# Attention and FFN on eight cores: transposing the probabilities of two heads with one DMA, and AV one step later

**Trace summary.** How to read it: one execution, slowest core, us unless ns; L and a number is a source line. 1 busy time by engine, 2 the same in 40 slices (tenths; PEclk the granted TensorE clock), 3 DMA queues, 4 the chain that set the end, 5 groups by cost and what they waited for, 6 DMA issues and landing times.

```text
span 2363.2 us, 29141 instructions; the slowest of 8 cores (2332.8 to 2363.2 us)
## 1 busy us (share of the span) xinstructions
PE 2124.9 (90%) x10120; PEld 960.9 (41%) x10120; DVE 875.8 (37%) x2090; ACT 442.9 (19%) x698; POOL 419.3 (18%) x434
## 2 busy tenths in 40 slices
PE   4799999998898989998887169999999899999997
PEld 1344444443343434444433024444444454444443
DVE  0230032003676767777666162121213522211224
ACT  0001000002444555555444140000000000000003
POOL 2000100025343433444434000000000000000000
PEclk8899999999998999999989589999999999999999
DMA  9971995315788899888887974444433213344426
GB/s 150 153 125 27 152 167 100 52 21 93 121 129 118 139 142 151 139 134 152 148 119 121 185 135 94 85 86 85 80 72 73 42 32 73 73 78 80 80 54 285
DMA packets 348815, 256.83 MB, mean 109 GB/s; under 512 B 306552, under 2 KB 308224, under 8 KB 347648
## 3 DMA queue, kind: packets, MB, share of 16 engines
q0 software_dynamic: 44128, 162.61, 39.4%
q1 hardware_dynamic: 304544, 92.34, 21.7%
HBM read 325.24 MB, written 16.78 MB: 145 GB/s over the span
## 4 chain that ended last, share of the span: by engine, by line
PE 79%; DMA 9%; SPq 5%; issue 2%; DVE 2%; ACT 1%; another core or an unknown queue 1%; POOL 0%; DVEq 0%; ACTq 0%; POOLq 0%
PE PS L361 19%; PE PS L319 19%; PE PS L253 13%; PE PS L234 9%; PE PS L239 9%; DMA RX<-RX 8%; SPq L723 5%; PE PS L280 4%; PE PS L267 2%; PE PS L268 2%; DMA RX<-wk_l 2%; ACT RX L432 1%; DVE RX L483 1%; PE PS L370 1%
## 5 line engine op out<-in xcount | busy, mean ns | idle before, releaser
L253 PE MATMUL PS<-RX 128*128 128x512 bf16 x2048 | 491.5, 386 | 1.5 <-ACT KVD L406 1.1
L361 PE MATMUL PS<-RX,KVD 128*128 128x512 bf16 x2048 | 452.5, 379 | 0.0
L319 PE MATMUL PS<-RX,KVD 128*128 128x512 bf16 x2048 | 443.2, 379 | 0.9 <-ACT KVD L419 0.9
L432 ACT ACTIVATE RX<-PS,rowmin 128x1152 bf16<-128x1152 f32 x256 | 312.3, 1220 | 410.2 <-DVE rowmin L508 225.1
L522 DVE TENSOR_TENSOR RX<-PS,RX 128x512 bf16<-128x512 f32 x128 | 88.6, 692 | 665.3 <-PE PS L370 333.6
L319 PEld LDWEIGHTS PS<-RX,KVD 128*128 128x128 bf16 x2048 | 200.0, 98 | 241.8 <-issue 1.8
L361 PEld LDWEIGHTS PS<-RX,KVD 128*128 128x128 bf16 x2048 | 199.4, 98 | 240.7
L253 PEld LDWEIGHTS PS<-RX 128*128 128x128 bf16 x2048 | 199.0, 100 | 241.0 <-issue 22.2
L508 DVE CUSTOM_DVE_ANT_0 PS<-PS,MISC,me 128x896 f32<-128x896 f32 x256 | 294.6, 1151 | 0.9 <-issue 0.6
L234 PE MATMUL PS<-RX 128*128 128x512 bf16 x1024 | 237.2, 396 | 48.0 <-DMA RX<-x_g 29.0
L501 DVE CUSTOM_DVE_ANT_0 PS<-PS,MISC 128x256 f32<-128x256 f32 x256 | 110.5, 432 | 331.4 <-PE PS L269 329.6
(11 more groups left out here) (65 smaller groups left out, 1038.3 us busy)
## 6 DMA issues: line engine op xcount, KB each, us to landing
RX<-wq_l POOLq DMA_DIRECT2D x32, 1024.0 KB, 10.0
RX<-wo_r POOLq DMA_DIRECT2D x32, 1024.0 KB, 14.5
RX<-W_r POOLq DMA_DIRECT2D x32, 1024.0 KB, 14.9
RX<-wk_l POOLq DMA_DIRECT2D x16, 1024.0 KB, 42.5
RX<-x_g POOLq DMA_DIRECT2D x16, 1024.0 KB, 25.2
RX<-wv_r POOLq DMA_DIRECT2D x16, 1024.0 KB, 10.1
y<-RX SPq DMA_DIRECT2D x8, 2048.0 KB, 6.3
RX<-x_t POOLq DMA_DIRECT2D x8, 1024.0 KB, 45.3
```

Source lines behind the costliest of these rows:

```text
L253: mm = t.matmul(bank(q_bank(n)), piece(piece_of(("wq", m)), 128, kc * 128), RX[:, x0:x0 + 512], start=(kc == 0), stop=(kc == DC - 1))
L319: mm = t.matmul(bank(n % 4), d_of(c, tl), RX[:, w0 + c * 512:w0 + (c + 1) * 512], start=(c == 0), stop=(c == DC - 1))
L361: t.matmul(bank(n % 4), d_of(c, tl), RX[:, w0 + c * 512:w0 + (c + 1) * 512], start=(c == 0), stop=False)
L432: a.activation(p_buf(i), PS[:, bs * 512:bs * 512 + KW], AF.Exp, scale=-1.0, bias=rowmin[:, g:g + 1], accum_out=sums[:, g:g + 1]).then_inc( ...
```

**Old kernel.**

- median of 3 runs: 2369.66 us (2360.11 to 2371.89)
- the profiled execution: 2364.86 us; span of its slowest core 2363.2 us
- spans of the 8 cores: 2332.8 to 2363.2 us, mean granted TensorE clock 0.957 to 0.966
- attention loop, by the first and last transposes: 562.6 to 1404.9 us
- busy over the span: PE 90%, DVE 37%, ACT 19%, POOL 18%
- DMA queue 1 (transposes and the output): 304544 packets, 92.34 MB, 21.7% of 16 engines
- DMA queue 0 (loads): 44128 packets, 162.61 MB, 39.4% of 16 engines
- 560 to 1260 us, five stretches of 140 us: PE busy 118.9, 125.2, 128.3, 132.6, 120.6 us; DMA share 0.74, 0.87, 0.87, 0.86, 0.83

**Computes.**

```
# x: (2, 4096, 4096); 32 query heads, 8 key/value heads, head size 128, window 1024
q, k, v = rope(x @ wq), rope(x @ wk), x @ wv
scores  = q . k * 128**-0.5, masked to (j <= i) & (j > i - 1024)
attn    = softmax(scores)
x = layernorm(x + (attn @ v) @ wo)
x = layernorm(x + x @ W.T + b + lora(x))     # lora: a rank of 8, 16, 32 or 64 chosen per token
```

**Patch.** One DMA transposes the probabilities of two neighbouring heads: 128 x 2304 in place of two of 128 x 1152. Its output is contiguous in each partition, laid out by head and then by key tile, where a head's nine tiles were 512 columns apart before. AV reads its four heads through a view with a stride. The semaphore is one for a pair, so the exponential of either head waits for the pair of the unit before. The first third of a unit's AV, which ended the step of head 3 one unit later, now runs in the step of head 0 two units later, the other thirds one step later as well; the Q projection is divided 7, 7, 7, 11 in place of 7, 7, 11, 7, and ScalarE's copy of the AV result moves by one head.

```diff
--- before.py
+++ after.py
@@ -178,6 +178,10 @@
             o = 11 * PC + 6144 + (i % 4) * KW
             return RX[:, o:o + KW]
 
+        def p_pair(pair):
+            o = 11 * PC + 6144 + 2 * pair * KW
+            return RX[:, o:o + 2 * KW]
+
         def pt_buf(u):
             o = 11 * PC + 6144 + 4 * KW + (u % 2) * 9 * 512
             return RX[:, o:o + 9 * 512]
@@ -199,7 +203,7 @@
         s_kv, s_kmul, s_kr, s_ve = sem("kv_job"), sem("k_muls"), sem("k_rotated"), sem("v_copied")
         s_q, s_qev, s_qmul, s_qrot = sem("q_piece"), sem("q_copied"), sem("q_muls"), sem("q_rotated")
         s_sc, s_me, s_mm, s_exp = sem("scores"), sem("edge_min"), sem("row_min"), sem("exped")
-        s_rcp, s_pn, s_pt = sem("sum_rcp"), sem("p_scaled"), [sem("p_transposed%d" % i) for i in range(G)]
+        s_rcp, s_pn, s_pt = sem("sum_rcp"), sem("p_scaled"), [sem("p_transposed%d" % i) for i in range(G // 2)]
         s_avm, s_av = sem("av_done"), sem("av_copied")
         s_wo, s_f = sem("wo_job"), sem("ffn_job")
         s_z, s_st = sem("z_added"), sem("z_stats")
@@ -272,12 +276,13 @@
             def av(u, j0):
                 hk, sg = divmod(u, NT)
                 if j0 == 0:
-                    for g in range(G):
-                        t.wait_ge(s_pt[g], 16 * (u + 1))
+                    for pair in range(G // 2):
+                        t.wait_ge(s_pt[pair], 16 * (u + 1))
                     if u >= 1:
                         t.wait_ge(s_av, u)
                 for j in range(j0, j0 + 3):
-                    mm = t.matmul(bank(7), v_of(hk, sg + j), pt_buf(u)[:, j * 512:(j + 1) * 512],
+                    mm = t.matmul(bank(7), v_of(hk, sg + j), pt_buf(u).rearrange(
+                        "p (g j q) -> p j g q", g=G, q=128)[:, j, :, :],
                                   start=(j == 0), stop=(j == 8))
                 if j0 == 6:
                     mm.then_inc(s_avm, 1)
@@ -295,15 +300,11 @@
                 u, g = divmod(i, G)
                 n = u + QLEAD
                 scores(i)
-                if g == 0 and u >= 2:
-                    av(u - 2, 3)
-                if g == 1 and u >= 2:
-                    av(u - 2, 6)
+                if g < 3 and u >= 2:
+                    av(u - 2, 3 * g)
                 if n < 64:
-                    q_mm(n, (0, 7, 14, 25)[g], (7, 14, 25, 32)[g])
-                if g == 3 and u >= 1:
-                    av(u - 1, 0)
-            for j in (3, 6):
+                    q_mm(n, 7 * g, (7, 14, 21, 32)[g])
+            for j in (0, 3, 6):
                 av(NU - 2, j)
             for j in (0, 3, 6):
                 av(NU - 1, j)
@@ -428,10 +429,10 @@
                     q_copy(u + QLEAD)
                 a.wait_ge(s_mm, i + 1)
                 if u >= 1:
-                    a.wait_ge(s_pt[g], 16 * u)
+                    a.wait_ge(s_pt[g // 2], 16 * u)
                 a.activation(p_buf(i), PS[:, bs * 512:bs * 512 + KW], AF.Exp, scale=-1.0,
                              bias=rowmin[:, g:g + 1], accum_out=sums[:, g:g + 1]).then_inc(s_exp, 1)
-                if g == 1 and u >= 2:
+                if g == 2 and u >= 2:
                     av_copy(u - 2)
             av_copy(NU - 2)
             av_copy(NU - 1)
@@ -714,13 +715,14 @@
         def sync_program(s):
             s.dma_start(out=c_thr[:, :], in_=thr).then_inc(s_gc, 16)
             s.dma_start(out=c_gb[:, :], in_=gb_b).then_inc(s_gc, 16)
-            for i in range(NS):
-                u, g = divmod(i, G)
-                s.wait_ge(s_pn, i + 1)
-                if g == 0 and u >= 2:
-                    s.wait_ge(s_avm, u - 1)
-                dst = pt_buf(u).rearrange("p (j g q) -> p j g q", g=G, q=128)[:, :, g, :]
-                s.dma_start_transpose(out=dst, in_=p_buf(i)).then_inc(s_pt[g], 16)
+            for u in range(NU):
+                for pair in range(G // 2):
+                    i = u * G + 2 * pair
+                    s.wait_ge(s_pn, i + 2)
+                    if pair == 0 and u >= 2:
+                        s.wait_ge(s_avm, u - 1)
+                    dst = pt_buf(u)[:, 2 * pair * KW:2 * (pair + 1) * KW].rearrange("p (j q) -> p j q", q=128)
+                    s.dma_start_transpose(out=dst, in_=p_pair(pair)).then_inc(s_pt[pair], 16)
             for tl in range(NT):
                 s.wait_ge(s_lo, NT + tl + 1)
                 s.wait_ge(s_la, tl + 1)
```

**Forecast.** In the attention loop TensorE nearly sets the pace, 10.8 us a unit, with the loss in late transposes. 2369.7 us plus 32 us (0.5 us by 64 units), stall effects cancelling, gave about 2400 us, range 2315 to 2455.

**Outcome.** Run time went up by 2.0%.

The changed kernel is slower by 2.0%: the ratio to the kernel before is 1.0198, 95% interval 1.0156 to 1.024. Its executions lie at 2407.8 to 2418.5 us, those of before at 2359.2 to 2371.9 us. In some executions of every kernel one die shows a lower clock and the time is some per cent longer; these are left out of all times and ratios here.

A forecast was written before the change was run, and what follows sets the result against it.

The forecast's parts named there:

- The forecast that coupling two heads leaves 4.1 us for a landing of 4.6 to 5.3 us: Attention loop: from head 1's scaling to the next unit's head 0 exponential is 4.1 us; a pair lands in 4.6 to 5.3.
- The size of the term, 0.5 us late in each of 64 units: Attention loop: pairs land 0.5 to 1.2 us late per unit; taken at 0.5 us by 64 units, 32 us slower.
- The assumption that in the stalls losses and gains cancel: In stalls, head 0's lost 3.6 us slack cancels against AV's smaller wait, with no more DMA work to drain; no net term.
- The gain given to the later AV, that AV's own wait becomes smaller and helps to cancel the stalls: AV matmuls, which waited 57.8 us for transposes, get a head step more, 2.65 us, so their wait becomes smaller.
- The strongest counter-case, that two-head transposes relieve the DMA engines: DMA queue drains sooner beside weight loads; a third of 239 us of waits goes, about 2300 us; faster by over 0.5%: 0.31.

**Why the prediction was right, and where its steps were off.**

The prediction was slower, 2400 us (2315 to 2455), where the kernel before takes about 2365: the direction and the size held. The measured ratio 1.0198 times 2364.9 is 2412 us. That the wait for both heads of a pair costs time was foreseen rightly; that the sum came so near is in part luck: the term that makes it up, 0.5 us a unit for the longer landing of a pair, was wrong in two ways that offset each other, and shorter landings with the same wait cost as much.

**The main cause.** The exponential of a head may overwrite its buffer only when both heads of its pair have been transposed. This closes a ring: exponential of the first head, exponential and scaling of the second, transpose, next exponential. Four kernels show it, all with the later AV and the new layout. With single transposes and a wait for the own head alone the time is 1.0074 of before, and with only the wait made common to two heads 1.022. With the DMA pairs and the common wait it is 1.0198, and with a third pair buffer, so that the wait looks one pair further back, 1.0054, though its pairs landed after 5.7 us, no sooner than the 5.2 us of the changed kernel. (To make room, that kernel also left out the load of the sine table, before the loop, and rotated the queries by the cosine table twice; its loop began when that of the changed kernel did, 564.9 against 565.5 us.) The wait is worth 1.4 to 1.5%, some 34 us of the 47, whether the transposes are single or in pairs.

**The forecast that coupling two heads leaves 4.1 us for a landing of 4.6 to 5.3 us.** Right: a pair lands in 5.2 us by the median, 4.5 us at best, and the exponential waited 93 times for 366.8 us, where it had waited 31 times for 180.9. But only the first pair of a unit was looked at. In the changed kernel the second is tighter: its waits are 61 of the 93 and 208 of the 367 us, by the exponentials in the trace (heads 0 and 2; heads 1 and 3 never wait). ScalarE's two copies stand between its heads, and its scaling takes longer (heads 2 and 3: 1.11 and 1.05 us, heads 0 and 1: 0.52 us, from 560 to 1260 us), when GpSimd rotates queries at that moment: at 904.50 us a scaling took 1.29 us beside a GpSimd multiplication that had begun at 904.32. The Trainium skill, "SBUF — State Buffer", section "SBUF: two separate sides", has VectorE in its 2-port modes and GpSimd share a port pair that one holds for a whole instruction while the other blocks. The trace agrees: the GpSimd instruction ends at 904.32 + 1.15 = 905.47 us, and the scaling, 0.52 us alone, ends only at 904.50 + 1.29 = 905.79. The scaling of a head went from 655 to 772 ns on average over 256 heads. This comes with the later AV and not with the pairs: with pairs and AV put back where it was, the scaling took 660 ns, and the first pair of a unit had the larger waits, 250 of 415 us.

**The size of the term, 0.5 us late in each of 64 units.** Mis-sized, in two ways that offset each other, and that is luck. The median unit grew by 1.8 us (11.2 to 13.0), not 0.5. On the other side, the long stalls beside weight loads shrank: the longest of the first 57 units was 24.4 us before and 16.2 us after. Over those 57 units the sum grew by 25 us (720.5 to 745.8), with 11 us more behind them, where a single wait for a transpose took 55.0 us and the longest before had taken 29.0.

**The assumption that in the stalls losses and gains cancel.** This step failed as a statement of its own. With single transposes and the common wait, the median unit stayed at 11.3 us and the loss sat in the long units: 11 of the first 57 took over 15 us, up to 25.1, each beside a weight load, where 5 had with the wait for the own head. With pairs the loss is spread over most units. The two kernels could not be told apart in time (1.022 and 1.0198, intervals overlapping), so merging two DMAs into one showed neither gain nor loss, once the wait is common. The forecast had blamed the longer landing for all of its 32 us; 3.3 us landings with the same wait cost as much.

**The gain given to the later AV, that AV's own wait becomes smaller and helps to cancel the stalls.** The wait went, the gain did not come. AV's waits fell from 57.8 to 3.4 us with the later AV alone, but the exponential's waits for transposes rose from 180.9 to 217.8 us, and TensorE's waits for exponentials ahead of the scores from 104.0 to 162.9 us: the wait moved to the next consumer in the same ring. Later AV alone took 2369.7 and 2370.2 us, 0.3% more than before; with the new layout and single transposes it took 1.0074 of before, the layout alone 1.0007; pairs took 1.0159 with AV where it was and 1.0198 with it later. So the later AV costs some 0.3 to 0.7%, but only the 1.0074 is clear of the noise. Why it costs rather than being neutral was not settled. One lead is VectorE's scaling: 634 to 660 ns on average in the kernels with AV where it was, 691 to 772 ns in all with the later AV.

**The strongest counter-case, that two-head transposes relieve the DMA engines.** The gain, which was to lead to about 2300 us, did not come. Queue 1's share did fall from 21.7% to 19.5% of the span, 513 to 469 us of engine time (21.7% of 2363.2, 19.5% of 2406.2). But the merge alone does not explain it: the same pairs with a third pair buffer took 21.9%, and single transposes with the common wait 20.7%. And no time came of it: those singles and the pairs of the changed kernel were equally slow. The Trainium skill, "DMA: Bandwidth & Descriptors", section "Issuing engines are not separate DMA queues", says that DMAs of several issuing engines interleave on the same 16 engines. The trace agrees: with single transposes and the common wait, both queues moved data between 783 and 799 us, and the five transposes in issue there landed in 8.1 us by the median instead of 3.3.

**What to carry to other kernels.**

Before two transfers are merged, ask who waits for their source buffers: the first half's buffer is now freed by the second half's completion. Follow that ring with its own durations (producer, processing of the second item, issue to landing) against the period, for every group of the ring and not only the first; if the slack is negative, a buffer more is what gives the time back, here 1.4 of the 2.0%. A consumer moved later because it waits may gain nothing where another consumer of the same late event stands behind it, as here.

**What the runs showed of the hardware.**

In these kernels a long stall costs clock as well as its own time. In the run with single transposes and the common wait, around the unit held up until 801.29 us:

```profile
780.00:792.00 12.00, 8.41 (x42) 3.69 (x40) 6.39 (x19) 4.63 (x9) 3.56 (x5) 1.00 1.20 184
792.00:801.00 9.00, 6.07 (x22) 2.21 (x19) 4.86 (x11) 0.90 (x2) 4.53 (x4) 0.81 1.18 117
801.00:805.00 4.00, 2.25 (x7) 0.91 (x8) 1.08 (x5) 2.52 (x4) 0.00 (x0) 0.69 0.51 114
805.00:809.00 4.00, 4.00 (x19) 1.78 (x18) 2.28 (x7) 1.80 (x3) 0.00 (x0) 0.88 0.41 78
809.00:813.00 4.00, 4.00 (x22) 1.88 (x21) 3.15 (x7) 1.80 (x3) 1.94 (x2) 1.00 0.48 74
```

The columns are busy time of TensorE, its weight loads, VectorE, ScalarE and GpSimd, then the granted clock, the DMA share (the time that packets took, which can overlap) and GB/s. TensorE stood idle twice, from 787.3 to 790.9 and from 798.1 to 802.7 us, and each time the clock fell from 1.00 (2.4 GHz) to 0.50 (1.2 GHz) soon after it had begun again: the 0.81 of 792 to 801 us holds the first dip, the 0.69 and 0.88 behind 801 us the second. It is back at 1.00 by 809 us. Where the loss is spread out as short waits, less clock went with it. From 560 to 1310 us the granted clock of the changed kernel was 0.97 (750 us):

```profile
560.00:1310.00 750.00, 646.74 (x3010) 282.49 (x3008) 531.74 (x1379) 349.00 (x572) 289.57 (x259) 0.97 0.74 128
```

and that of the kernel before:

```profile
560.00:1310.00 750.00, 650.79 (x3023) 291.16 (x3021) 506.93 (x1394) 360.95 (x577) 295.08 (x268) 0.94 0.84 134
```

The kernel with single transposes and the common wait, as slow as the changed one but with its loss in long units, had 0.94 there as well. This may be part of why a median unit 1.8 us longer made only 25 us over 57 units; no run separated it.
